# Two banks for the folds, and layer 3's masks times sh made in layer 0 and kept in DRAM, in a four-layer graph network

**Profiler page.** One profiled execution on the slowest core, in us unless ns is written; L12 is line 12 of the kernel. 1 busy time (PEld: TensorE's weight loads), 2 busy tenths in 40 slices (PEclk: granted clock), 3 DMA queues, 4 the chain that ended last, 5 costly groups with the idle time before them and its releaser, 6 DMA issues.

```text
span 5041.5 us, 116615 instructions
## 1 busy us (share of the span) xinstructions
PE 4352.1 (86%) x29963; PEld 2830.1 (56%) x29963; DVE 2823.7 (56%) x7953; ACT 2159.2 (43%) x4605; POOL 3277.7 (65%) x3346
## 2 busy tenths in 40 slices
PE   2889899989799999998899999999978888888883
PEld 1444444444455555555566666666656666666662
DVE  5344444444333333333566666666657888888886
ACT  2455555555455555554555555555541111111110
POOL 0777766676577777776666666666637767667761
PEclk7889989999898999998899999999988888888886
DMA  5555555555466666665555555555535555555552
GB/s 192 152 156 160 155 154 156 153 161 155 137 189 191 185 190 188 189 188 168 161 150 148 153 154 151 150 151 154 152 107 154 153 151 149 147 153 152 149 149 77
DMA packets 498849, 791.98 MB, mean 157 GB/s; under 512 B 157173, under 2 KB 366454, under 8 KB 498678
## 3 DMA queue, kind: packets, MB, share of 16 engines
q0 software_dynamic: 159936, 436.95, 30.8%
q1 hardware_dynamic: 199094, 181.07, 12.2%
q10 hardware_dynamic: 139776, 173.47, 10.5%
HBM read 636.96 MB, written 154.14 MB: 157 GB/s over the span
## 4 chain that ended last, share of the span: by engine, by line
PE 58%; issue 12%; DVE 10%; POOL 8%; DMA 5%; DVEq 3%; ACT 3%; SPq 1%; ACTq 0%; POOLq 0%
POOL rows L553 8%; PE ps_fold L644 7%; PE ps_sum L623 7%; PE ps_edge L904 5%; PE ps_edge L669 4%; PE ps_node L569 4%; PE ps_edge L680 3%; PE ps_edge L688 3%; PE ps_edge L689 3%; PE ps_edge L685 3%; PE ps_edge L687 3%; PE ps_node L570 3%; DMA rows<-table,idx 3%; PE ps_sum L632 3%; PE ps_sum L627 2%
## 5 line engine op out<-in xcount | busy, mean ns | idle before, releaser
L553 POOL DMA_INDIRECT rows<-table,idx x3332 | 3275.3, 983 | 1579.5 <-issue 1045.9
L1518 ACT COPY parts<-ps_sum 96x256 f32<-96x256 f32 (+1 forms) x1176 | 429.0, 365 | 1647.7 <-PE ps_sum L632 987.6
L644 PEld LDWEIGHTS ps_fold<-stacked,parts 96*128 96x128 f32 (+1 forms) x4704 | 654.3, 200 | 572.7 <-issue 379.1
L644 PE MATMUL ps_fold<-stacked,parts 96*128 96x32 f32 (+1 forms) x4704 | 744.0, 282 | 232.2 <-DVE acc L1109 208.8
L1109 DVE TENSOR_TENSOR acc<-acc,ps_fold 128x64 f32 x1176 | 258.4, 220 | 741.3 <-PE ps_fold L644 641.6
L623 PE MATMUL ps_sum<-rows,hot 128*32 128x256 f32 x4998 | 585.7, 410 | 24.0 <-DMA rows<-table,idx 22.7
L669 PE MATMUL ps_edge<-arena,m_sums 128*128 128x384 f32 (+1 forms) x882 | 431.7, 603 | 52.7 <-DMA arena<-in_rbf 52.3
L904 PE MATMUL ps_edge<-zeros,ident 128*128 128x512 bf16 x1470 | 459.0, 427 | 0.0
L1154 DVE SCALAR_TENSOR_TENSOR rows<-ps_edge,ew,rows 128x256 f32<-128x256 f32 x539 | 260.8, 484 | 322.8 <-PE ps_edge L689 311.5
L1561 ACT ACTIVATE rows<-rows 128x768 f32<-128x768 f32 (+1 forms) x294 | 237.6, 808 | 376.5 <-DVE rows L1154 376.5
L623 PEld LDWEIGHTS ps_sum<-rows,hot 128*32 128x32 f32 x4998 | 135.6, 111 | 324.0 <-issue 274.0
(11 more groups left out here) (199 smaller groups left out, 7821.3 us busy)
## 6 DMA issues: line engine op xcount, KB each, us to landing
r<-arena ACTq DMA_DIRECT2D x294, 192.0 KB
r_sb<-r SPq DMA_DIRECT2D x294, 192.0 KB
rows<-table,idx POOLq DMA_INDIRECT x3332
zg<-zg_stage ACTq DMA_DIRECT2D x98, 384.0 KB
early_sb<-zg SPq DMA_DIRECT2D x98, 384.0 KB, 4.7
arena<-in_raw SPq DMA_DIRECT2D x296, 96.0 KB
h_t_in<-h_t ACTq DMA_DIRECT2D x196, 128.0 KB
early_sb<-in_raw SPq DMA_DIRECT2D x196, 96.0 KB
```

Of the source, the lines that this page charges most:

```text
L553: pool.indirect_dma_start(rows[:, t, :], None, table[l], bass.IndirectOffsetOnAxis(ap=idx[:, t:t + 1], axis=0)).then_inc(rows_in[k], 16)
L644: mm = pe.matmul(ps_acc[:, c, :], parts[0:n * WIN, k % 2, c * P:(c + 1) * P], stacked[0:n * WIN, :], start=True, stop=True, skip_group_che ...
L1518: act.copy(parts[0:n * WIN, k % 2, :], ps_parts[0:n * WIN, :]).then_inc(parts_out, 1)
```

**Timings so far.**

- median of 3 runs: 5033.61 us (5026.01 to 5036.93)
- profiled execution: 5043.4 us, span 5041.5 us
- busy over the span: PE 86%, DVE 56%, ACT 43%, POOL 65%
- 150 to 1300 us, layer 0: PE 1019.3, DVE 487.5, ACT 608.4, POOL 788.5 us busy; granted clock 0.91, DMA 53%
- 1400 to 2400 us, layer 1: PE 938.2, DVE 370.2, ACT 507.8, POOL 739.1 us busy; granted clock 0.91, DMA 63%
- 2500 to 3700 us, layer 2: PE 1109.7, DVE 767.3, ACT 696.1, POOL 755.3 us busy; granted clock 0.94, DMA 51%
- 3900 to 4900 us, layer 3: PE 854.7, DVE 821.8, ACT 158.7, POOL 699.1 us busy; granted clock 0.87, DMA 52%

**Reference program.**

```python
h = relu(layernorm(x)); x = x + L0(h)   # sum of edge_weight * h[src]
h = relu(layernorm(x)); x = x + L1(h)   # sum of (h @ W2.T)[src]
h = relu(layernorm(x)); x = x + L2(h)   # sum of relu(h[src] + edge_emb(edge_attr_65))
h = relu(layernorm(x)); x = x + L3(h)   # below
# L3: tpw from an MLP of edge_attr_16, sh = edge_attr_4
m0e = tpw[:, 0] * x0 * sh0 + tpw[:, 3] * einsum('ecx,ex->ec', x1, sh1) * inv3
m1e = tpw[:, 1] * x0 * sh1 + tpw[:, 2] * x1 * sh0
msg0 = segment_sum(m0e, rcv); msg1 = segment_sum(m1e, rcv)
# then W_lin, a polynomial B of A0 and sum(A1*A1), WB, and statistics over all nodes
```

**Patch.** In layer 0 each group's mask is also multiplied by sh into a staging ring, which ScalarE's queue stores in DRAM; in layer 3 the same queue loads it into the `hot4` ring, and the comparison and the product there are gone. In layers 0 and 1 odd groups fold into `ps_tp` instead of `ps_fold`, a fold waits only for the addition before the last one, and the addition is ahead of the next mask in VectorE's order; the node transpose moves to `ps_node`. In layer 2 two folds and additions come earlier and some node steps later. In layer 3 the squares of the outputs are no longer summed apart from the sums: `t_out` holds values in its first 64 columns and squares in the rest. The polynomial's first two steps come one position earlier. The window starts are loaded in two halves, ahead of their use.

```diff
-ADDED_LATE = ((-2,), (), (-1,), (1,), (), (3,))
+ADDED_LATE = ((-2,), (), (-1,), (), (), (3,))
...
+        hot4_stage = arena[:, 11 * MW:14 * MW].rearrange("p (t k w) -> p t k w", t=RING * 3, k=4)
...
-        ps_acc = ps_fold[:, :, 0:WIN]
+        def fold_tile(l, k, nw):
+            return ps_tp[:, 2:4, 0:WIN] if l < 2 and nw == 1 and k % 2 else ps_fold[:, :, 0:WIN]
+        def turned(l):
+            return ps_tp[:, 0:2, :] if l >= 2 else ps_node[:, 1, :].rearrange("p (c n) -> p c n", c=2)
...
# pe_sum
+            if l == 3 and nw == 1:
+                pe.wait_ge(hot4_in[k % RING], (it - a) * 32 + (k // RING) * 16 + 16)
+            else:
+                pe.wait_ge(hot_ready, (it * NG + k) * nw + (w + 1))
# pe_fold
-            pe.wait_ge(added, g + NG * nw)
+            pe.wait_ge(added, g - 1 + NG if l < 2 and nw == 1 else g + NG * nw)
# pe_edges_2
-            pe_z(pe, i, 3)
-            pe_fold(pe, it, 0, 0, 1)
+            pe_z(pe, i, 3, (0, 1))
+            pe_fold(pe, 2, it, 0, 0, 1)
+            pe_z(pe, i, 3, (2,))
+            pe_fold(pe, 2, it, 1, 0, 1)
             node(6)
             pe_sum(pe, 2, it, 2, 0, 1)
-            pe_fold(pe, it, 1, 0, 1)
...
# PE_PARTS, layer 2
-                    [(8, pe_node_a), (12, pe_turn_y), (14, pe_second), (20, pe_turn), (22, pe_up)],
+                    [(8, pe_node_a), (12, pe_turn_y), (16, pe_second), (22, pe_turn), (23, pe_up)],
# ve_hot
+            if l == 0 and nw == 1:
+                slot = ring_of(k)
+                ve.wait_ge(hot_part, part)
+                ve.wait_ge(sh_in[k // 3], i * 16 + 16)
+                ve.wait_ge(hot4_out[k % RING], (i * 2 + k // RING) * 16 + 16)
+                pass_waits(ve)
+                ve.tensor_tensor(hot4_stage[:, slot:slot + n, :, :], hot[:, t0:t0 + n, :].unsqueeze(2).broadcast_to([P, n, 4, WIN]),
+                                 sh[:, t0:t0 + n, :].unsqueeze(3).broadcast_to([P, n, 4, WIN]), ALU.mult).then_inc(hot4_made, 1)
+                ve.wait_ge(hot4_made, i * NG + k + 1)
# ve_node_sums
-            ve.wait_ge(o_sqd, b + 1)
-            ve.tensor_tensor(o_sq[0:m, :], o_sq[0:m, :], h_new[0:m, :], ALU.add).then_inc(o_summed, 1)
# ve_parts, layers 2 and 3
-                    [(7, sums_in), (9, ve_first), (11, ve_layer_norm), (15, ve_second), (16, ve_stats), (18, ve_scale)],
-                    [(7, sums_in), (11, ve_poly_a), (12, ve_poly_b), (13, ve_poly_c), (20, ve_node_sums)]][l]
+                    [(7, sums_in), (9, ve_first), (11, ve_layer_norm), (17, ve_second), (18, ve_stats), (20, ve_scale)],
+                    [(7, sums_in), (10, ve_poly_a), (11, ve_poly_b), (13, ve_poly_c), (20, ve_node_sums)]][l]
...
+        def ve_group_early(ve, l, i, it, k, node, first):
+            if k >= LAG or not first:
+                ve_add(ve, l, it, k - LAG, 0, 1, start_of(ve, k))
+            if k + 2 < NG:
+                ve_hot(ve, l, it, k + 2, 0, 1)
+            for m in MLP_REST_AT[l][k]:
+                ve_r3_lo(ve, l, i, m)
+            if k == EARLY_LO:
+                ve_early_lo(ve, it)
+            node(2 * k)
+            node(2 * k + 1)
+            if k == EARLY_Z:
+                ve_early_out(ve, it)
...
+        def ve_group_3(ve, l, i, it, k, node, first):
+            ve_u(ve, i, it, k, 1)
+            if k >= LAG or not first:
+                ve_add(ve, l, it, k - LAG, 0, 1, start_of(ve, k))
+            node(2 * k)
+            node(2 * k + 1)
...
+        def act_hot4_out(act, i, k):
+            t0, n = GROUPS[k]
+            act.wait_ge(hot4_made, i * NG + k + 1)
+            act.dma_start(hot4_dram[bass.ds(i, 1), k, :, 0:n * 4 * WIN].rearrange("a p n -> (a p) n"),
+                          hot4_stage[:, ring_of(k):ring_of(k) + n, :, :].rearrange("p t k w -> p (t k w)")).then_inc(hot4_out[k % RING], 16)
+        def act_hot4_in(act, i, k):
+            n = GROUPS[k][1]
+            act.dma_start(hot4[:, ring_of(k):ring_of(k) + n, :, :].rearrange("p t k w -> p (t k w)"),
+                          hot4_dram[bass.ds(i, 1), k, :, 0:n * 4 * WIN].rearrange("a p n -> (a p) n")).then_inc(hot4_in[k % RING], 16)
...
# act_edges, layer 3
                     act_parts_behind(act, it, k, first)
+                    if k or not first:
+                        act_hot4_in(act, *((i, k + 2) if k + 2 < NG else (i + 1, k + 2 - NG)))
# act_edges, layer 0
+                    if l == 0 and k == 0:
+                        act_hot4_out(act, i, 0)
+                    if l == 0 and k + 1 < NG:
+                        act_hot4_out(act, i, k + 1)
# act_o
-            act.copy(t_out[:, :], ps_node[:, 1, :]).then_inc(o_copied, 1)
-            act.activation(h_new[:, :], ps_node[:, 1, :], ACT.Square).then_inc(o_sqd, 1)
+            act.copy(t_out[:, 0:C], ps_node[:, 1, 0:C])
+            act.activation(t_out[:, C:D], ps_node[:, 1, C:D], ACT.Square).then_inc(o_copied, 1)
```

**Effect.** The kernel now needs 4.0% less time.

The kernel after takes 4831.77 us (4830.76 to 4833.27, 4 runs) against 5035.27 us before (4 runs, 5026.01 to 5040.14); the ratio is 0.9598, 95% interval 0.9582 to 0.9615. It is 203.5 us faster, where 110 were forecast.

The account below looks back on a forecast made before the run. The prediction took no single engine as full in layer 3, GpSimd's gathers as the next limit in layers 0 and 3, and PE as binding layer 2: 5034 - 65 - 40 - 5 = 4924 us, range 4860 to 4985.

Parts of the forecast that it names:

- Taking 4.5 us of VectorE's work out of layer 3 gives 65 us.: Layer 3: masks times sh (3.2 us) and comparisons (1.3 us) leave VectorE's path each iteration; 65 us expected.
- The gathers leave only 76 us to win in layer 3.: Layer 3: GpSimd's 17 gathers an iteration are the next limit, leaving 1.55 us an iteration, 76 us over 49 iterations.
- Layer 0 gains 40 us.: Layer 0: GpSimd's gathers allow 86 us; half expected, 40 us, as VectorE's new product and store sit in the path.
- A second bank with additions first ends PE's wait before the fold.: Layer 0: PE waits 97.1 us in 900 for the addition before a fold; most of that should end.
- Layer 2 is bound by PE, whose work stays, and gives next to nothing.: Layer 2: PE's work stays, so fold order and moved steps give 5 us for layers 1 and 2 together.
- 1.2 MB an iteration each way land in time.: New mask transfers, 192 KB per group, on queues busy 53%, asked for about three groups ahead, should land in time.
- The way to the other side: Products and transfers slow layer 0 by 3 us an iteration, layer 3's gain halved: about 5140 us; slower given 0.07.

**Why the prediction was wrong.**

The direction was right, the time was not: 4924 us with a range from 4860 to 4985 was forecast, and 4831.8 us was measured. The main cause of the gain lies in layers 2 and 3, which gave 100 and 124 us. Before, PE stood for one late result in each of their iterations and then worked for 3 to 7 us at 1.2 GHz, half its clock. With two folds and additions of layer 2 earlier and its node steps later, and with layer 3's window starts (the columns of `acc` to which a group's sums are added) loaded ahead of their use and its additions ahead of the node steps, those stretches are gone in layer 2 and fewer in layer 3: the granted clock rose from 0.94 to 1.00 and from 0.87 to 0.96. The edit with the longest text, the masks times sh made in layer 0, made the kernel slower by 94 us.

- **"Taking 4.5 us of VectorE's work out of layer 3 gives 65 us."** This step failed. With the masks made in layer 3 again and everything else kept, layer 3 took only 16 us more, with VectorE busy 88% there. The largest part of what had held layer 3 was a chain: 0.97 us in which VectorE loaded six window starts ahead of an addition, 1.9 us for which PE waited behind it, and a clock at 1.2 GHz behind that. With the starts loaded in one stretch again, on top of the restored masks, layer 3 lost 59 us; with the old order of node step and addition instead, 28 us. Work on the path from u to the matmuls was priced at its full length up to the next limit, where the chain through one late addition was what held the layer.
- **"The gathers leave only 76 us to win in layer 3."** The limit was the right one, its size was not: 124 us were won. The mean of the waits put down to issue, 0.33 us, was taken as what must lie between two gathers, and the gather itself at its mean in the slower kernel, 0.98 us. In the kernel after they are 0.305 and 0.949 us, 21.3 us for 17, where the forecast's terms made 23.9 - 1.55 = 22.3.
- **"Layer 0 gains 40 us."** Wrong in sign: it lost 20. The forecast took 86 us as the most to be won and 46 of them, about half, as the price of the new product and store. The first was right: without the product and its stores layer 0 took 1087 us, 86 less than before, and its gathers waited no longer than 0.3 us each. The price was mis-sized: with them layer 0 took 106 us more. Leaving out the stores gave back 29 of those; the other 77 came with 3.2 us of products an iteration in VectorE's in-order chain, by elimination. The waits show ScalarE waiting for VectorE, and PE for ScalarE's copy, behind it. How much of this is the clock (0.92 from 200 to 1100 us, 0.94 without the stores, 0.95 without product and stores) is open. That VectorE was busy only 42% there was no protection.
- **"A second bank with additions first ends PE's wait before the fold."** The wait did end, but the second bank was not what ended it: with one bank and no product PE's waits for the addition before a fold were gone too (107.2 us in 1000 before) and layer 0 took only 12 us more, and with one bank beside the product it took 28 us less. That leaves the additions ahead of the masks as the likely cause; no run put them back.
- **"Layer 2 is bound by PE, whose work stays, and gives next to nothing."** This missed most: layer 2 gave 100 us. PE's work did stay, but not the clock that it ran at, which went from 0.94 to 1.00; the forecast priced PE's time as if that were fixed. With the folds and additions at their old places layer 2 lost 74.5 us and the clock fell to 0.95; with the node steps at theirs, 31.6 us (the kernel 22 by the medians). With the folds at their old places and PE's wait filled by 14 matmuls on zeros, 64 of the 74.5 came back. And in the run with the late folds the same wait of 2.02 us is followed by the low clock in 28 of 34 iterations, which take 27.0 us, and not in the other 6, which take 25.4.
- **"1.2 MB an iteration each way land in time."** It is 1.1 MB (17 tiles of 64 KB). In layer 3 the loads did land in time: it is fastest with them, at a DMA share of 0.71. In layer 0 the stores and VectorE's wait for their slots cost the 29 us.
- **The way to the other side**, the products and transfers slowing layer 0 by 3 us an iteration with layer 3's gain halved, was the right mechanism in layer 0 at a smaller size, 2.2 us an iteration. Layer 3 was not slowed by the loads: it is 16 us faster with them than with its masks made there. The loss was outweighed by gains that the forecast had no term for.

In all: the masks' move cost 94 us (4831.8 against 4738.2), and everything else gave 297 (5035.6 against 4738.2).

**What to carry to other kernels.**

When an engine waits once an iteration, look at the rows behind the wait for its clock before pricing it; a wait cut by 0.65 us was worth 1.5 us an iteration here, since it took a slow stretch of 1.6 us a time with it. Work moved to a layer where an engine is less busy is not free if that engine's order there feeds others, so price the chain it stands in, not the busy share. And a change of many parts is worth taking apart even when it won: this one would have won 94 us more without its largest part.

**What the runs showed of the hardware that was not expected.**

- The length of PE's wait alone doesn't tell whether the clock falls behind it. With layer 2's folds late, a wait of 2.02 us was followed by a stretch at 1.2 GHz in 28 of 34 iterations and by none in 6; with the old node steps one of 1.4 us was in 7 of 35; in the kernel before one of 1.13 us was in all 33; in the kernel after one of 1.37 us never was. In the run with the late folds 14 small matmuls on zeros in the gap kept 2.4 GHz and made the kernel 63 us faster.
- Loading six registers from SBUF in one go cost VectorE 0.97 us of standing still in each iteration of layer 3, and the profile shows it only as "issue" before the next instruction. Loaded in two parts, ahead of use, the part with four starts shows as 0.36 us of "issue" an iteration with the masks made in layer 3, and layer 3 took 59 us less.
- A gather of 128 rows cost GpSimd 0.949 us in layer 3 after, at a DMA share of 0.71, and 630.36 / 642 = 0.982 us before, at 0.52. The 0.305 us between two gathers were the same in layer 3 after (199.0 / 653) and in layer 3 with the masks made there again (179.1 / 588). The Trainium skill, page "DMA: Bandwidth & Descriptors", section "SWDGE vs HWDGE vs iDMA", says that for such transfers "a Q7 core runs C++ to compute the descriptor bytes". That the price of a gather did not grow with the traffic agrees with this; why it was higher before was not parted.
